# A three-stage vision tower on one core: first pair loaded in four parts, dispatch's first turn reordered, and waits between the weight low parts

## The chip, the cores and the metric

The kernel runs on one core of one Trainium2 chip. The number to compare is the time of one execution in microseconds (us), the median of three runs. The engines are TensorE (PE; its weight loads are listed as PEld), VectorE (DVE), ScalarE (ACT), GpSimd (POOL) and SyncE (SP, which here only issues transfers). They run their own instruction streams and meet at semaphores.

## The reference, cut to what matters

```python
def reference(x, W, Wk, Wq, Wv, Wlr, blr, Ws, bs, gate_w, gate_b, w1, w2, w3):   # names shortened
    # tokenizer: 16-sample patches with step 8 over time, real FFT, one product
    xp = jnp.pad(x, ((0, 0), (0, 0), (0, 8), (0, 0)), mode='edge')      # x is (16, 64, 128, 64)
    patches = jnp.transpose(xp[:, :, idx, :], (0, 4, 2, 3, 1))
    xf = jnp.fft.rfft(patches, axis=-2, norm='ortho')
    h = (jnp.concatenate([xf.real..., xf.imag...], axis=-1) @ W.T).reshape(B, V * N, -1)
    # attention: one gradient step of a two-layer memory over all tokens, then a read with the new weights
    keys, queries, values = ln(h) @ Wk, ln(h) @ Wq, ln(h) @ Wv
    gWs, gbs = jax.grad(loss_fn)((Ws, bs))
    h = h + _lmm(adamw_step(Ws, gWs), adamw_step(bs, gbs), queries)
    # experts: 16 experts, the two likeliest of each token
    logits = jnp.einsum('bsd,de->bse', ln(h), gate_w) + gate_b
    ...
    hidden = jax.nn.silu(h1) * h2
    return h + jnp.einsum('bseo,bse->bso', jnp.einsum('bseh,eho->bseo', hidden, w3), dispatch)
```

There are 16 samples of 1024 tokens with 64 features, 16,384 tokens in all. The FFT and the tokenizer's product are folded into one small matrix M, made on the chip.

## The kernel before

The program has three phases, each a block that ends with a barrier of all engines.

**Phase A, tokens and gradients.** Eight pairs of samples are worked on one after the other. A pair's input (x, with one row of overlap) lies in a buffer `xb` that has two halves and no second copy: the transfer for a half of the next pair is issued when TensorE has finished the tokenizer's products on that half (`s_tok[half]`, L252 to L257). SP issues everything in order: first the constants `cst` (128 by 1204 numbers), then the tokenizer's weights twice, then the two halves of the first pair. TensorE first makes M from `cst` and the weights (L461), DVE copies it out (L355), and then `stage1(half)` (L449) runs 16 products of 512 columns, two sample halves side by side, into the bank `tok`. For the first pair both halves are done before anything else; for later pairs these products are dealt out as fillers between the steps of the pair before, after a list (`FIRST_ORDER` for the first pair: two transposes `t_h`, then seven fillers, then the transposes `t_x` of the normalised tokens, and so on).

**Phase B, dispatch.** The memory is updated, and then eight turns of one pair each compute the final tokens `T`, centre and normalise them, form the gate's logits (TensorE L1074), pick two experts for every token and count them (DVE L913 to L938), rank them by two small products on TensorE (L1079, L1080), and write the slot numbers (DVE L962). POOL then sends the 16 tiles of a turn to memory with 16 indirect transfers (L711), 128 in all. In a turn TensorE also works for the next pair: `z_0`, `z_1x`, `z_1s` (L1022, L1025, L1040) and the sums `t_kept`, `t_query`, `t_rest` (L1046, L1051, L1057). ScalarE's order in a turn is: next tokens (L729), next first silu (L733), squares (L738), copies of the transposed tokens (L748), high parts (L753), kept parts (L743), next second silu, a part of the expert weights (L758), tanh of the difference (L762). At the end DVE makes the table for phase C and then the low parts of the expert weights, `w12l = w12 - w12h`, in eight operations of 128 by 512 (L1016), each behind a wait on ScalarE's high part that has been met for long.

**Phase C, experts.** Two passes over 144 tiles: SP loads rows, TensorE, ScalarE and DVE run the expert, POOL sends the rows on (L1259) or to the output (L1263).

Of the kernel before, what the change touches and what calls it, by code (L numbers as in the profile page):

```python
# [4 lines left out]
F32 = mybir.dt.float32  # L5
# [13 lines left out]
G = 2  # L19
# [32 lines left out]
_CONST = dict(ident=128, fold=128, tri=128, ids=2 * NT, mask=REGIONS * 2 * NT, keys=NE, first=REGIONS,  # L52
              incl=REGIONS, tile=NTILES, expert=PICKS, origin=PICKS, dft=OG * LEN)
CONST_AT, CONST_N = {}, 0
for _name, _n in _CONST.items():
    CONST_AT[_name] = (CONST_N, CONST_N + _n)
    CONST_N += _n

# [118 lines left out]
def phase_a(nc, ctx, sb, sem, ps, const, env):  # L177
# [8 lines left out]
    with ExitStack() as a:  # L186
# [32 lines left out]
        x_in = [sem("x_in0"), sem("x_in1")]  # L219
        s_tok = [sem("s_tok0"), sem("s_tok1")]  # L220
# [8 lines left out]
        def load_half(q, it, half):  # L229
            for g in range(G):  # L230
                b = it * G + g
                n = SLOTS if half == 0 else SLOTS - 1
                for rp in range(RP):
                    q.dma_start(xb[rp * C:(rp + 1) * C, half, g, 0:n, :],
                                x_rows[bass.ds(b, 1), rp, :, half * 8:half * 8 + n, :]).then_inc(x_in[half], 16)
                    if half == 1:
                        q.dma_start(xb[rp * C:(rp + 1) * C, half, g, n, :].rearrange("p (q v) -> p q v", q=Q),
                                    x_last[bass.ds(b, 1), T - 1, :, :].rearrange("a c v -> c a v").to_broadcast([C, Q, V])
                                    ).then_inc(x_in[half], 16)

        per_half = [16 * G * RP, 32 * G * RP]

        with nc.Block() as block:  # L243

            @block.sync
            def _(sp):
                sp.dma_start(cst[:, :], consts[:, :]).then_inc(c_in, 16)
# [91 lines left out]
            def _(dve):  # L339
# [98 lines left out]
                turns(dve, turn)  # L438

            @block.tensor  # L440
            def _(pe):
# [14 lines left out]

                pe.wait_ge(c_in, 16)
# [25 lines left out]
                def body(it, k, kt, more):  # L483
# [99 lines left out]
                    def fills():  # L583

                        for half in range(2):
                            pe.wait_ge(x_in[half], (it + 2) * per_half[half])
                            yield from stage1(half)
# [29 lines left out]
def phase_b(nc, ctx, sb, sem, ps, const, env):  # L617
# [9 lines left out]
    with ExitStack() as a:  # L627
# [29 lines left out]
        queried, q_in, par_in = sem("g_query"), sem("g_q_in"), sem("g_par")  # L657
# [17 lines left out]
        with nc.Block() as block:  # L675
# [49 lines left out]
            def _(act):  # L725
# [9 lines left out]
                def turn(it, two_turns, r, more):  # L735
# [40 lines left out]
                    for c in range(2):  # L776
                        next_token(c)
                    for c in range(2):
                        next_first(c)
                    for c in range(2):  # L780
                        square(c)
                    for c in range(2):
                        transposed(c)
                    for c in range(2):
                        high(c)
# [776 lines left out]
```

## Time and profile before

| | us |
|---|---|
| median of three runs (932.01 to 932.86) | 932.77 |
| the profiled execution's own time | 931.38 |
| its span | 929.6 |

| engine | busy us | share of the span |
|---|---|---|
| PE | 674.8 | 73% |
| PEld | 446.2 | 48% |
| DVE | 436.7 | 47% |
| ACT | 358.1 | 39% |
| POOL | 417.6 | 45% |

By the timeline phase A takes the first 310 us, phase B the stretch from there to 522 us, phase C the rest. Busy shares are averages over three phases that have different limits, so what a change is worth is read at its place. In the rows, "[3.51 <-DMA xb]" behind an instruction is how long its engine was idle before it and what ended that; "issue" means that the profile shows nothing it waited for. A time such as "1.98" with "x4" is the stretch of four merged instructions.

### The profile page before, as it was taken

Reading aid. Unit: us, or ns where it says so; the run is one execution under the profiler, and the core shown is the slowest. Engines: PE = TensorE matmul, PEld = TensorE weight load, DVE = VectorE, ACT = ScalarE, POOL = GpSimd, SP = SyncE. Lnnn points to the kernel's source line nnn. Section 1 sums busy time; section 2 is a strip of 40 time slices with the busy share of each in tenths; the row PEclk is TensorE's granted clock in tenths of the full one; section 3 lists DMA queues with packets and bytes.
Section 4 is the critical chain, followed back from the end, with each engine's and each line's share of the span. In section 5 each row is a group of like instructions: output and inputs, shape, how many; then the busy total and the mean of one; then the engine's idle time right before and its main releaser. Section 6 shows DMA issues by size and latency. Waiting matters only on the chain. (4 is left out here: it accounts for less than half of the span.)

```text
span 929.6 us, 16130 instructions
## 1 busy us (share of the span) xinstructions
PE 674.8 (73%) x4427; PEld 446.2 (48%) x4428; DVE 436.7 (47%) x998; ACT 358.1 (39%) x789; POOL 417.6 (45%) x433
## 2 busy tenths in 40 slices
PE   3789999999986988987731387767762687776760
PEld 2224434434442655665530276656652566665660
DVE  1155765665576289998884033323231232332330
ACT  0044435345443455433320154444441354444430
POOL 2000000000000007777777267777777277777774
PEclk9999999999997999999955599899896798899985
DMA  9996778966900662222221345555451433434320
GB/s 179 195 186 111 138 125 143 183 125 123 178 1 1 106 158 79 76 77 76 77 79 65 105 130 161 162 149 164 145 159 47 127 96 94 113 95 111 94 76 6
DMA packets 118036, 104.96 MB, mean 113 GB/s; under 512 B 27390, under 2 KB 111813, under 8 KB 118008
## 3 DMA queue, kind: packets, MB, share of 16 engines
q1 hardware_dynamic: 99400, 74.26, 39.4%
q0 software_dynamic: 17808, 30.19, 9.6%
q10 hardware_dynamic: 800, 0.16, 0.2%
q8 instruction: 14, 0.23, 0.1%
q14 instruction: 14, 0.11, 0.0%
HBM read 70.96 MB, written 35.61 MB: 115 GB/s over the span
## 5 line engine op out<-in xcount | busy, mean ns | idle before, releaser
L1259 POOL DMA_INDIRECT routed_rows<-cx x143 | 139.5, 976 | 62.1 <-issue 39.6
L1263 POOL DMA_INDIRECT out_dram<-cx x143 | 140.4, 982 | 59.0 <-issue 41.1
L711 POOL DMA_INDIRECT routed_rows<-rows x128 | 131.5, 1027 | 76.6 <-issue 74.5
L1378 DVE TENSOR_TENSOR chid<-cgl,ch 128x512 f32<-128x512 f32 (+1 forms) x74 | 49.8, 672 | 193.2 <-ACT cgl L1302 193.0
L1431 PE MATMUL ct<-cst,cx 128*128 128x128 f32 x288 | 50.6, 300 | 121.7 <-DMA cx<-routed_rows 121.4
L702 POOL MEMSET nW<- 128x256 f32 x1 | 0.3, 311 | 304.2 <-POOLq L243 304.2
L449 PE MATMUL tok<-xb,M 128*64 128x512 f32 x512 | 122.9, 615 | 11.9 <-DMA xb<-in_x_dram 11.9
L1450 PE MATMUL cyp<-w3s,chT 128*128 x576 | 93.7, 311 | 10.3 <-issue 6.1
L1302 ACT ACTIVATE cgl<-ch,cx 128x128 f32<-128x128 f32 x288 | 82.3, 368 | 46.5 <-PE ch L1439 46.0
L1431 PEld LDWEIGHTS ct<-cst,cx 128*128 128x128 f32 x288 | 32.8, 148 | 133.7 <-DMA cx<-routed_rows 133.6
L1450 PEld LDWEIGHTS cyp<-w3s,chT 128*128 128x128 f32 x576 | 79.4, 213 | 25.7 <-issue 25.4
L1438 PE MATMUL ch<-w12h,cxT 128*128 x288 | 86.5, 329 | 4.5 <-issue 2.9
L1439 PE MATMUL ch<-w12l,cxT 128*128 x288 | 77.6, 297 | 0.0
L1369 DVE TENSOR_TENSOR cwy<-cyp,cx 128x256 f32<-128x256 f32 (+1 forms) x74 | 30.8, 416 | 99.4 <-PE cyp L1450 99.2
L449 PEld LDWEIGHTS tok<-xb,M 128*64 128x64 f32 x512 | 33.9, 140 | 90.8 <-issue 83.4
L1347 ACT COPY chT<-ct 128x512 f32<-128x512 f32 x70 | 41.1, 587 | 92.3 <-PE ct L1444 92.3
L1438 PEld LDWEIGHTS ch<-w12h,cxT 128*128 128x128 f32 x288 | 60.4, 210 | 11.8 <-issue 11.2
L1439 PEld LDWEIGHTS ch<-w12l,cxT 128*128 128x128 f32 x288 | 60.3, 209 | 0.0
L1444 PE MATMUL ct<-cst,chid 128*128 128x128 f32 x288 | 52.0, 308 | 8.7 <-DVE chid L1378 8.6
L1357 ACT CAST cxT<-ct 128x512 fp32r<-128x512 f32 x66 | 38.9, 590 | 47.1 <-PE ct L1431 47.0
L292 ACT COPY hT<-tok 128x512 f32<-128x512 f32 x16 | 9.4, 586 | 95.6 <-PE tok L449 95.6
L1444 PEld LDWEIGHTS ct<-cst,chid 128*128 128x128 f32 x288 | 38.5, 160 | 13.8 <-DVE chid L1378 13.6
(226 smaller groups left out, 1119.6 us busy)
## 6 DMA issues: line engine op xcount, KB each, us to landing
cx<-routed_rows SPq DMA_DIRECT2D x288, 99.0 KB, 2.0
xb<-in_x_dram SPq DMA_DIRECT2D x32, 576.0 KB, 9.5
xb<-in_x_dram SPq DMA_DIRECT2D x32, 512.0 KB, 9.4
routed_rows<-pad SPq DMA_DIRECT2D x2, 1683.0 KB, 17.5
routed_rows<-cx POOLq DMA_INDIRECT x143
out_dram<-cx POOLq DMA_INDIRECT x143
xb<-in_x_dram SPq DMA_DIRECT2D x32, 64.0 KB, 9.1
w<-in_L_ffn_w_dram SPq DMA_DIRECT2D x4, 512.0 KB, 9.9
```

The costliest lines, as they stand in the source:

```text
L449: last = pe.matmul(S[half][g * D:(g + 1) * D, :].rearrange("p (m v) -> p m v", v=V), M[:, hh, q, :], xb[:, half, g, hh:hh + 8, q * V:(q + ...
L711: pool.indirect_dma_start(out=xs[0], out_offset=bass.IndirectOffsetOnAxis(ap=rows[r][:, t, SLOT:SLOT + 1].bitcast(U32), axis=0), in_=rows[ ...
L1259: pool.indirect_dma_start(out=xs[1], out_offset=bass.IndirectOffsetOnAxis(ap=xt[j][:, t, NEXT:NEXT + 1].bitcast(U32), axis=0), in_=xt[j][: ...
L1263: pool.indirect_dma_start(out=out_rows, out_offset=bass.IndirectOffsetOnAxis(ap=xt[j][:, t, ID:ID + 1].bitcast(U32), axis=0), in_=xt[j][:, ...
L1302: last = act.activation(gl[:, k, t * HID:(t + 1) * HID], HP[k][:, t, 0:HID], ACT.Silu, scale=xt[at.j][:, t, ROOT:ROOT + 1])
L1347: act.copy(hT[:, at.j % 2, :], T2B[:, :]).then_inc(s["hT"], 1)
L1378: return dve.tensor_tensor(hid[:, k, :].rearrange("p (t h) -> p t h", h=HID)[:, ts, :], gl[:, k, :].rearrange("p (t h) -> p t h", h=HID)[: ...
L1431: mm = pe.transpose(T1B[:, t * 128:(t + 1) * 128], xt[at.j][:, t, 0:2 * D], ident)
L1438: pe.matmul(HP[k][:, t, :], lhs, w12h_f[:, bass.ds(cols[t], 2 * HID)], start=True, stop=False)
L1439: mm = pe.matmul(HP[k][:, t, :], lhs, w12l_f[:, bass.ds(cols[t], 2 * HID)], start=False, stop=True)
L1444: mm = pe.transpose(T2B[:, t * 128:(t + 1) * 128], hid[:, at.j % 2, t * 128:(t + 1) * 128], ident)
L1450: mm = pe.matmul(YP[k][:, t, :], hT[:, k, t * 128:(t + 1) * 128], w3s[:, bass.ds(cols[t], 128)], start=True, stop=True)
```

## The change

Four things change.

1. The constants are cut in two: `ident` and `dft` (192 columns) go first, the other 1012 columns go behind the first pair's input, with a semaphore of their own that DVE waits for at the end of phase A.
2. The first pair's halves are each loaded in two parts (slots 0 to 4 and 5 to 8), with a semaphore each, and `stage1_part` runs 16 products of 256 columns on each part. The loop's waits on `x_in` count one pair less.
3. In the first turn of the dispatch (`begins(it)`), TensorE does `t_x` and `logits` ahead of the next pair's `z_0` and `z_1x`, and ScalarE does squares, transposed copies and high parts ahead of the next pair's tokens and first silu. The first turns are written out ahead of the loops, and the wait on `wq_in` moves behind the logits.
4. Each low part of the expert weights increments `w_low`, and the next one waits for it.

The start of SP's queue in the kernel before; `cst` are the constants, `X` holds the tokenizer's weights, `xb` is the input:

```order
L247 DMA cst<-in_consts_dram 128x1204
L249 DMA X<-in_L_tok_W_dram 72x16x64 x2
L234 DMA xb<-in_x_dram 64x9x256 x4
L234 DMA xb<-in_x_dram 64x8x256
L237 DMA xb<-in_x_dram 64x4x64
```

And in the kernel after:

```order
L256 DMA cst<-in_consts_dram 128x192
L258 DMA X<-in_L_tok_W_dram 72x16x64 x2
L238 DMA xb<-in_x_dram 64x5x256 x4
L238 DMA xb<-in_x_dram 64x4x256 x4
L238 DMA xb<-in_x_dram 64x5x256 x4
L238 DMA xb<-in_x_dram 64x3x256
L241 DMA xb<-in_x_dram 64x4x64
```

The same bytes of input follow in the same order, cut at other places; 1012 of the 1204 columns of constants have left the head of the queue and stand behind the last of these.

TensorE in the first turn of the dispatch, before; `bxt` are the centred tokens, `bgate` the logits, `nWq` the folded new weights, `brank` the ranks:

```order
L1022 MATMUL bxz<-bx,nWq 128x512 [waits b_x]
L1063 ISA
L1067 MATMUL bxz<-cst,bxt 128x128 [waits b_s0,b_v]
L1067 MATMUL bxz<-cst,bxt 128x128 x3
L1063 REGISTER_ALU
L1067 MATMUL bxz<-cst,bxt 128x128 [waits b_s0,b_v]
L1067 MATMUL bxz<-cst,bxt 128x128 x3
L1025 MATMUL bz<-bx,nWq 128x512 x2
L1071 ISA
L1074 MATMUL bgate<-wg,bx 128x32 [waits b_x2T]
```

And after:

```order
L1105 MATMUL bxz<-cst,bxt 128x128 [waits b_v,b_zero,b_gate_in]
L1105 MATMUL bxz<-cst,bxt 128x128 x3
L1105 MATMUL bxz<-cst,bxt 128x128 [waits b_v]
L1105 MATMUL bxz<-cst,bxt 128x128 x3
L1112 MATMUL bgate<-wg,bx 128x32 [waits b_x2T]
L1112 MATMUL bgate<-wg,bx 128x32 x3
L1112 MATMUL bgate<-wg,bx 128x32 [waits b_x2T]
L1112 MATMUL bgate<-wg,bx 128x32 x3
L1060 MATMUL bxz<-bx,nWq 128x512 [waits b_x,g_wq]
L1060 MATMUL bxz<-bx,nWq 128x512 [waits b_x]
L1063 MATMUL bz<-bx,nWq 128x512 x2
```

The transposes no longer wait for the next pair's first silu (`b_s0`), and the four products with `nWq` stand behind the logits; what follows (L1040 and on, the ranks last but for one sum) keeps its order.

ScalarE in the same turn, before:

```order
L733 ACTIVATE bs<-bxz,nb 128x512 [waits b_z0]
L737 ISA
L738 ACTIVATE bsq<-bxt 128x512 [waits b_v]
L737 REGISTER_ALU
L738 ACTIVATE bsq<-bxt 128x512 [waits b_v]
L748 COPY bx<-bxz 128x512 [waits b_Tx] x2
L751 REGISTER_ALU
L753 CAST rows<-bxt 128x8x64 [waits b_v,b_free0] x2
L743 COPY rows<-bt 128x8x64 [waits b_free0,b_T] x2
```

And after:

```order
L843 COPY nWq<-bgate 128x256 [waits g_fold]
L760 ACTIVATE bsq<-bxt 128x512 [waits b_v]
L770 COPY bx<-bxz 128x512 [waits b_Tx]
L760 ACTIVATE bsq<-bxt 128x512 [waits b_v]
L770 COPY bx<-bxz 128x512 [waits b_Tx]
L775 CAST rows<-bxt 128x8x64 [waits b_v,b_free0] x2
L751 COPY bx<-X 128x512 [waits b_T] x2
L755 ACTIVATE bs<-bxz,nb 128x512 [waits b_z0] x2
L765 COPY rows<-bt 128x8x64 [waits b_free0,b_T] x2
```

The two squares and the two transposed copies are interleaved and stand right behind the copy of `nWq`; the next pair's tokens and silu come after the high parts. The diff, cut to its core:

```diff
-_CONST = dict(ident=128, fold=128, tri=128, ids=2 * NT, mask=REGIONS * 2 * NT, keys=NE, first=REGIONS,
-              incl=REGIONS, tile=NTILES, expert=PICKS, origin=PICKS, dft=OG * LEN)
+_CONST = dict(ident=128, dft=OG * LEN, fold=128, tri=128, ids=2 * NT, mask=REGIONS * 2 * NT, keys=NE, first=REGIONS,
+              incl=REGIONS, tile=NTILES, expert=PICKS, origin=PICKS)
...
-                load_half(sp, 0, 0)
-                load_half(sp, 0, 1)
+                for half in range(2):
+                    for part, (first, end) in enumerate(((0, PART), (PART, SLOTS))):
+                        load_slots(sp, 0, half, first, end, x_part[half][part])
+                sp.dma_start(cst[:, EARLY_N:CONST_N], consts[:, EARLY_N:CONST_N]).then_inc(c_rest, 16)
...
+                def stage1_part(half, ms):
+                    for hh in range(2):
+                        for q in range(Q):
+                            for g in range(G):
+                                last = pe.matmul(S[half][g * D:(g + 1) * D, :].rearrange("p (m v) -> p m v", v=V)[:, ms, :], M[:, hh, q, :],
+                                                 xb[:, half, g, hh + ms.start:hh + ms.stop, q * V:(q + 1) * V],
+                                                 start=(hh == 0 and q == 0), stop=(hh == 1 and q == Q - 1))
+                    if ms.stop == 8:
+                        last.then_inc(s_tok[half], 1)
...
-                    pe.wait_ge(x_in[half], per_half[half])
-                    for _ in stage1(half):
-                        pass
+                    for part in range(2):
+                        pe.wait_ge(x_part[half][part], per_part[half][part])
+                        stage1_part(half, slice(part * 4, part * 4 + 4))
...
+                    if begins(it):
+                        for c in range(2):
+                            square(c)
+                            transposed(c)
+                        for c in range(2):
+                            high(c)
+                        for c in range(2):
+                            next_token(c)
+                        for c in range(2):
+                            next_first(c)
...
+                    if begins(it):
+                        for c in range(2):
+                            t_x(c)
+                        for c in range(2):
+                            logits(c)
+                        pe.wait_ge(wq_in, 2)
...
                     dve.wait_ge(s["w_hi"], e // 2 + 1)
-                    dve.tensor_tensor(w12l[:, e:e + 2, :], w12[:, e:e + 2, :], w12h[:, e:e + 2, :].bitcast(F32), ALU.subtract)
+                    if e:
+                        dve.wait_ge(w_low, e // 2)
+                    dve.tensor_tensor(w12l[:, e:e + 2, :], w12[:, e:e + 2, :], w12h[:, e:e + 2, :].bitcast(F32), ALU.subtract
+                                      ).then_inc(w_low, 1)
```

## Rows read from the trace of the kernel before

**Rows 1.** The page, sections 2 and 5: share of the DMA engines, POOL's sends.

```profile
DMA  9996778966900662222221345555451433434320
...
L711 POOL DMA_INDIRECT routed_rows<-rows x128 | 131.5, 1027 | 76.6 <-issue 74.5
```

**Rows 2.** Windows: stretch; PE, PEld, DVE, ACT, POOL busy; PEclk, DMA share, GB/s.

```profile
30.00:32.00 2.00, 2.00 (x12) 0.55 (x8) 0.00 (x0) 0.00 (x0) 0.00 (x0) 1.00 1.07 177
32.00:34.00 2.00, 0.63 (x4) 0.20 (x2) 0.69 (x3) 0.58 (x1) 0.00 (x0) 1.00 0.81 129
...
46.00:48.00 2.00, 0.00 (x0) 0.00 (x0) 1.91 (x5) 1.23 (x2) 0.00 (x0) 0.90 1.16 202
48.00:50.00 2.00, 1.93 (x6) 0.69 (x8) 1.76 (x9) 0.00 (x0) 0.00 (x0) 0.50 1.19 207
50.00:52.00 2.00, 2.00 (x10) 0.59 (x8) 1.86 (x6) 0.00 (x0) 0.00 (x0) 0.75 1.20 191
```

**Rows 3.** Timeline of phase A's start: start us, duration us, engine, line, operation.

```profile
17.53 0.99 DVE L355 COPY M<-tok 64x128 f32<-64x128 f32 x4 [2.42 <-PE tok L461]
...
23.31 8.95 PE L449 MATMUL tok<-xb,M 128*64 128x512 f32 x32 [5.81 <-DMA xb<-in_x_dram]
...
35.23 7.09 PE L449 MATMUL tok<-xb,M 128*64 128x512 f32 x32 [2.60 <-DMA xb<-in_x_dram]
...
43.47 1.09 PE L480 MATMUL chain<-cst,hT 128*128 128x128 f32 x8 [0.52 <-DVE wkq L369]
...
48.07 7.66 PE L449 MATMUL tok<-xb,M 128*64 128x512 f32 x28 [3.51 <-DMA xb<-in_x_dram]
...
55.66 1.10 PE L480 MATMUL chain<-cst,xt 128*128 128x128 f32 x8
```

**Rows 4.** Timeline of the dispatch's first turn, up to the first send.

```profile
325.63 0.37 ACT L810 COPY nWq<-bgate 128x256 f32<-128x256 f32 x1 [4.21 <-PE bgate L1128]
...
326.02 0.69 DVE L889 SCALAR_TENSOR_TENSOR bxt<-bm,bt 128x512 f32<-128x512 f32 x1
326.58 1.98 PE L1022 MATMUL bxz<-bx,nWq 128*128 128x512 f32 x4 [0.99 <-ACT bx L729]
...
329.19 1.14 ACT L738 ACTIVATE bsq<-bxt 128x512 f32<-128x512 f32 x2
...
331.15 0.17 DVE L897 TENSOR_SCALAR bvar<-bv 128x16 f32<-128x16 f32 x1
...
333.32 1.96 PE L1040 MATMUL bz<-bs,nW 128*128 128x512 f32 x4
...
339.52 1.05 PE L1051 MATMUL bt<-wkq,bx 128*128 128x128 f32 x8
...
342.64 0.19 PE L1079 MATMUL brank<-cnt,tri 128*128 128x32 bf16 x1 [2.07 <-DVE cnt L938]
...
347.18 1.01 POOL L711 DMA_INDIRECT routed_rows<-rows  x1 [36.30 <-issue]
```

**Rows 5.** Timeline: the second turn's slots are ready; the 17th send starts.

```profile
365.30 0.28 DVE L962 CAST rows<-bslotf 128x32 uint32<-128x32 f32 x1
...
368.42 0.96 POOL L711 DMA_INDIRECT routed_rows<-rows  x1 [0.30 <-issue]
```

**Rows 6.** Timeline of the third turn: one send and DVE's operations beside it.

```profile
382.62 0.68 DVE L955 TENSOR_TENSOR bSL<-bSC,bbase 128x512 f32<-128x512 f32 x1
...
383.33 0.69 DVE L957 TENSOR_TENSOR bSL<-bSL,bOH 128x512 f32<-128x512 f32 x1
...
382.78 1.35 POOL L711 DMA_INDIRECT routed_rows<-rows  x1 [0.30 <-issue]
```

**Rows 7.** Timeline around the weights' low parts, and phase C's first load.

```profile
495.12 0.96 POOL L711 DMA_INDIRECT routed_rows<-rows  x1 [0.30 <-issue]
...
495.58 4.89 DVE L1016 TENSOR_TENSOR w12l<-w,w12h 128x512 fp32r<-128x512 f32 x8
498.02 3.29 POOL L711 DMA_INDIRECT routed_rows<-rows  x1 [1.94 <-issue]
501.61 0.96 POOL L711 DMA_INDIRECT routed_rows<-rows  x1 [0.30 <-issue]
...
523.36 33.78 SPq L1243 DMA_DIRECT2D cx<-routed_rows  x36
```

More of the change, by code:

```diff
@@ L57 @@
     CONST_N += _n
+EARLY_N = CONST_AT["dft"][1]
 def constants():
@@ L219, in phase_a @@
         x_in = [sem("x_in0"), sem("x_in1")]
+        x_part = [[sem(f"x_part{half}{part}") for part in range(2)] for half in range(2)]
+        c_rest = sem("c_rest")
         s_tok = [sem("s_tok0"), sem("s_tok1")]
@@ L774, in next_token @@
                             fetch(it + 1, c, it * 2 + (c + 1))
[L776 to L785, printed above, removed]
+                    if begins(it):
[8 more added lines that the diff above has]
+                            next_first(c)
+                    else:
+                        for c in range(2):
+                            next_token(c)
+                        for c in range(2):
+                            next_first(c)
+                        for c in range(2):
+                            square(c)
+                        for c in range(2):
+                            transposed(c)
+                        for c in range(2):
+                            high(c)
                     for c in range(2):
@@ L810, in _ @@
                 act.copy(nWq[:, :, :], GB[:, 0:256].rearrange("p (l n) -> p l n", l=2)).then_inc(wq_in, 1)
-                with act.Fori(0, PAIRS // 2 - 1, 1) as two_turns:
+                turn(0, 0, 0, True)
+                turn(1, 0, 1, True)
+                with act.Fori(1, PAIRS // 2 - 1, 1) as two_turns:
                     for r in range(2):
@@ L1063, in t_x @@
                         pe.wait_ge(s["v"], reached(it, "xc", c))
-                        if more:
+                        if more and not begins(it):
                             pe.wait_ge(s["s0"], (it + 1) * 2 + (c + 1))
@@ L1088, in turn @@
                             z_0(it + 1, c)
-                    for c in range(2):
-                        t_x(c)
+                    if not begins(it):
+                        for c in range(2):
+                            t_x(c)
                     if more:
@@ L1093, in turn @@
                             z_1x(c)
-                    for c in range(2):
-                        logits(c)
+                    if not begins(it):
+                        for c in range(2):
+                            logits(c)
                     if more:
@@ L1130, in _ @@
                 pe.wait_ge(z, 3)
-                pe.wait_ge(wq_in, 2)
-                with pe.Fori(0, PAIRS - 1, 1) as it:
+                turn(0, True)
+                with pe.Fori(1, PAIRS - 1, 1) as it:
                     turn(it, True)
@@ L1149, with begins @@
 K = len(STEPS)
+def begins(it):
+    return isinstance(it, int) and it == 0
 def reached(it, name, c=0):
```

26 lines of the change are left out of this document (17 added, 9 removed).

## Prediction

> **What bounds the kernel now.** I read the page first, for what limits each phase, then the windows and the timeline at the four places that the change touches.
>
> The page's DMA line stands at 9 over the first three slices of 23 us and falls to 6 and 7 behind them [rows 1]: the start of phase A moves bytes as fast as it can, the steady state does not. The windows confirm it: around 46 to 52 us the DMA engines are full at 191 to 207 GB/s, and the only slack on the way there is the stretch 30 to 34 us at 177 and 129 GB/s [rows 2]. TensorE waits three times for input: 5.81 us before the first half, 2.60 us before the second, 3.51 us before the next pair's first half at 48.07 us [rows 3].
>
> Phase B is read from POOL. Its 128 sends are busy 131.5 us and have 76.6 us of idle before them, of which 36.30 us precede the first one [rows 1, 4]. The rest, 40.3 us over 127 gaps, is 0.32 us each, its own issue, so from 347.18 us on POOL runs back to back, 0.96 + 0.30 = 1.26 us a send. In the second turn the slots are ready at 365.58 us and the 17th send starts only at 368.42 us: DVE is ahead by 2.84 us [rows 5]. So phase B ends with POOL: what counts is when its first send starts and what makes a send longer. One place does: beside the weights' low parts [rows 7].
>
> **The change part by part.**
>
> *A, start of phase A.* 1012 of 1204 columns leave the queue's head, 518 of 616 KB (4 bytes by 128 rows). At the stretch's 200 GB/s [rows 2] that is 2.6 us for M and for all input of the first pair. The first half lands at 23.3 - 2.6 = 20.7 us; its first part, 5 of 9 slots of 2.36 MB (four transfers of 64 by 9 by 256 numbers), 5 us ahead of that, at 15.7 us, about when M is copied out (18.52 - 2.6 = 15.9 us). The first 16 short products then hide under the second part's transfer. If the pace is the first half's (8.95 us for a half, 4.5 us a part), the first half is done at about 25.3 instead of 32.26 us, and the second, whose last part lands near 32.6 us and needs 3.5 us, at 36.1 instead of 42.3 us. The transposes at 43.47 us move to about 38.
>
> What is late next is the input of the second pair. The list puts seven fillers, which need it, between those transposes and the next ones at 55.66 us, and it lands at 48.07 us [rows 3]. Ahead of it the queue carries the same bytes as before, the late constants too. Earlier issue (25 instead of 32 us) can only close the hole between 30 and 34 us: 4 us at 200 GB/s less what the rows show, 188 KB or 0.9 us at most; the queue caught up part of it behind, so I take 0.5. Against that stands TensorE's clock. At 46 to 52 us the granted clock is 0.90, 0.50, 0.75 [rows 2], so part of the 7.66 us of fillers ran at the 1.2 GHz level; after the 5.81 us of idleness the first half took 8.95 against 7.09 us for the second, 1.9 us more [rows 3]. The fillers are 28 of such 32 instructions, 6.2 us at the second half's pace, and took 1.5 us more. The idleness before them grows from 3.5 to some 9 us; if they then pay the first half's 1.9 us, 0.4 us are lost, and I charge 0.3. Sum: 0.5 - 0.3 = 0.2 us gained. Bounds: 0.9 us gained; 0.4 lost, if the hole gives nothing. The extra weight loads of the short products lie in the shade of transfers. The wait for the late constants stands at the end of phase A, some 270 us after they land: nothing.
>
> *B, first turn of the dispatch.* Before, ScalarE goes from the copy of nWq (end 326.00) over two token copies and two silu to the squares at 329.19 us, though the centred tokens are there at 326.71 [rows 4]. Now the first square starts at 326.05, the first copy at 326.6, the second square behind 326.71 at 327.17 (0.57 us an operation, half of 1.14), done 327.8; with DVE's 0.7 us for the second sum the variance starts at 328.55 instead of 331.15 us: 2.6 us earlier. The logits end near 329.4 and are not late. All of DVE up to the counts moves by 2.6 us, and TensorE's ranks could run at 342.64 - 2.6 = 340.04 us.
>
> But the ranks stand behind the next pair's work. The token copies now come after six operations of 0.57 us, at 329.45, so z_0 starts at 330.1 us; four products at 0.86 us (1.98 us is two and a tail of 0.26) put z_1s at 333.5 against 333.32, and what ended at 339.52 + 1.05 = 340.57 us ends at 340.75 [rows 4]. The ranks run there: 342.64 - 340.75 = 1.9 us gained, and the first send with them, at 345.3. The second turn's DVE work follows with its slack of 2.84 us, so all 128 sends move. Bounds: 2.6 us if the ranks slip in sooner; 0, if TensorE, idle around 329.5, came back at the lower level and paid the 1.9 us that the first half of phase A paid.
>
> *W, low parts.* Eight operations without a gap, 4.89 us, 0.61 each. The send after 495.12 should start at 496.38 and the one behind it at 497.65. They start at 498.02 and (the next) at 501.61 us: 3.96 us lost, and the send ends (501.31) 0.84 us after DVE does (500.47) [rows 7]. In a turn, a send of 382.78 us that starts inside one operation of two inputs ends at 384.13, which is 0.83 us after that operation's end (383.30), although the next one starts 0.03 us later and runs to 384.02 [rows 6]. There the two are chained by a semaphore, as the low parts are now: a gap of 0.03 us was enough for the send to pass. With a step of 0.71 us (rows 6: 382.62 to 383.33) the eight take 5.7 us, each send beside them is held to the end of the operation in which it starts and then needs 0.83 us. From 496.38: held to 497.0, done 497.8; 498.1, held to 498.4, done 499.2; 499.5, 499.85, 500.7; 501.0, 501.3, 502.1; the next starts at 502.4 instead of 501.4. Loss 1.0 us; as the phase between the two can be another, I take 1.3, and a gain of 2.7. Bounds: 3.5 gained (hardly any hold); 0.9 lost, if POOL gets through no gap and the stretch is 5.7 instead of 4.89.
>
> The row first: of eight operations back to back, none let a send finish [rows 7]. The Trainium skill (SBUF — State Buffer, section SBUF: two separate sides) says that VectorE and GpSimd take the shared port pair whole, one instruction at a time, and the other is blocked for that instruction. By that every one of the seven borders was an opening already, and waits would bring nothing.
>
> *Sum.* 0.2 + 1.9 + 2.7 = 4.8 us. Nothing lies between POOL's last send and the first load of phase C at 523.36 us that changes, and phase C starts that much earlier, alike inside. Against the profiled execution: 931.38 - 4.8 = 926.6 us, span 924.8. The median is 1.4 us above the profiled one: 932.77 - 4.8 = 928.0 us.
>
> **The rivals.**
> 1. *The waits bring nothing* (W = 0): 932.77 - 2.1 = 930.7 us. For it: the send that began at 498.02 did so at a border of two operations, so borders are passable in part. Against: rows 6.
> 2. *B stays hidden.* If in the second turn DVE loses its 2.84 us, POOL waits for slots and only W and A are left: 929.9 us. Against: the reordered work is the next pair's, and it ends only 0.2 us later than before.
> 3. *The start pays in full.* If the second pair's input is limited by how late it is issued and not by bytes, the transposes' 5.4 us pass on: 932.77 - 10.0 = 922.8 us. Against: 191 to 207 GB/s up to 48 us.
> 4. *Slower: TensorE's clock in the first turn.* If TensorE falls to 1.2 GHz in the new idleness near 329.5 us and stays there through the 10.6 us of work up to the ranks (330.1 to 340.75), the ranks come at 351.3, 8.7 us later than before, and with A and W 5.8 us are lost: 938.6 us. The kernel is slower than before once more than 4.8 us of that work run at half pace, since each adds its own length. Against: the fillers and the first half, after pauses of 3.51 and 5.81 us, paid 1.5 and 1.9 us [rows 3], and here the pause is under 1 us.
> 5. *The change does not do what it says*: the transposed copies come before TensorE's transposes are done. They wait at most 0.1 us by the times above; inside B's range.
>
> **How the numbers follow.** Forecast 0.55, rival 1 0.19, rival 2 0.12, rival 3 0.06, rival 4 0.05, others 0.03. The range: with A 0.9, B 2.6 and W 3.5 it would be 925.8; I go to 925.5 for a part of rival 3. The high end takes in rivals 1 and 2, and B at 1.5 with nothing from A and W: 931.3. A measurement of this kernel tells about 0.2% (1.9 us) from none, that is below 930.9 us: the forecast, rivals 2 and 3 and a good half of rival 1 are faster, 0.81; the other part of rival 1 and a few mishaps are the same, 0.14; slower 0.05.
>
> **What would show it.** In the profile after: the first half's products start near 16 us and the first transposes near 38, but the fillers still wait for input at 47 to 48 us, and the transposes of 55.66 us move by less than 1 us. The variance of the first turn is 2.6 us earlier relative to the phase's start, the ranks 1.9, with TensorE instead of DVE late there, the first send 1.9. Beside the low parts no send is longer than 1.6 us, and four sends start there where one did. Wrong if the fillers start before 46 us, if a send still takes 3 us beside the low parts, or if a send waits for DVE in the second turn.

## The result, and the profile after

The changed kernel takes 924.56 us (median of 5 runs, 923.89 to 927.5), the kernel before 932.77 us in runs beside it: 0.9919 of the time, interval 0.9902 to 0.9937, or 7.6 us less (5.9 to 9.1); the two medians themselves are 8.2 us apart. 928.0 us were predicted, with a range down to 925.5. The direction was right, the size too small, and the time lies below the range.

The profiled execution after took 924.56 us, with a span of 922.7 us (before 929.6). Two lines of its page, DMA in 40 slices and the sends of the dispatch:

```profile
DMA  9995868967900582222222445555541533333320
L733 POOL DMA_INDIRECT routed_rows<-rows x128 | 130.3, 1018 | 74.0 <-issue 72.2
```

Against [rows 1] the sends are 1.2 us less busy and have 2.6 us less idle in front of and between them. Where the 6.9 us of span come from, by the starts of five things in the two timelines:

| | before | after | gained up to there | so in this stretch |
|---|---|---|---|---|
| POOL starts phase B (`nW`) | 310.04 | 308.54 | 1.50 | A: 1.50 (predicted 0.2) |
| first send | 347.18 | 343.06 | 4.12 | B: 2.62 (1.9) |
| last send | 518.05 | 512.70 | 5.35 | W and the sends: 1.23 (2.7) |
| first load of phase C | 523.36 | 518.00 | 5.36 | 0.01 (0) |
| end of the span | 929.6 | 922.7 | 6.90 | phase C: 1.54 (0) |

The last term isn't the change's: from its first load to the end of the span phase C lasted 404.7 (this profile) to 406.5 us in all 16 profiles of this study, in no order that goes with an edit. So the gain came from elsewhere than foretold: A and B brought more, W less.

**The start of phase A**, in the timeline of the kernel after (start, duration, engine, line, operation, idle before and what ended it):

```profile
15.30 0.99 DVE L366 COPY M<-tok 64x128 f32<-64x128 f32 x4 [2.42 <-PE tok L483]
16.35 8.50 PE L473 MATMUL tok<-xb,M 128*64 128x256 f32 x64 [1.08 <-DVE M L366]
25.27 3.67 PE L473 MATMUL tok<-xb,M 128*64 128x256 f32 x32
31.57 5.36 PE L473 MATMUL tok<-xb,M 128*64 128x256 f32 x32 [2.62 <-DMA xb<-in_x_dram]
38.08 1.09 PE L502 MATMUL chain<-cst,hT 128*128 128x128 f32 x8 [0.52 <-DVE wkq L380]
45.56 8.36 PE L461 MATMUL tok<-xb,M 128*64 128x512 f32 x28 [6.39 <-DMA xb<-in_x_dram]
53.85 1.09 PE L502 MATMUL chain<-cst,xt 128*128 128x128 f32 x8
```

The first half runs at 16.35 and the transposes at 38.08 us, as foretold. But the second pair's input lands at 45.56 us instead of 48.07 [rows 3]. The fillers then take 8.36 instead of 7.66 us, at a granted clock of 0.74 instead of 0.81, so 0.7 of the 2.5 us are lost again. That this comes from the longer idleness (6.39 instead of 3.51 us) is not shown: over the 16 profiles the fillers take 6.23 to 9.17 us in no order that follows it. The run low_only, with phase A as before, and low_psum, with phase A as after:

```profile
47.70 9.16 PE L449 MATMUL tok<-xb,M 128*64 128x512 f32 x28 [3.64 <-DMA xb<-in_x_dram]
45.03 7.77 PE L461 MATMUL tok<-xb,M 128*64 128x512 f32 x28 [7.75 <-DMA xb<-in_x_dram]
```

**The first turn of the dispatch** after; subtract another 1.50 us from [rows 4] before comparing:

```profile
324.39 0.63 ACT L760 ACTIVATE bsq<-bxt 128x512 f32<-128x512 f32 x1
324.92 0.58 ACT L770 COPY bx<-bxz 128x512 f32<-128x512 f32 x1
326.45 1.14 ACT L775 CAST rows<-bxt 128x512 fp32r<-128x512 f32 x2
326.78 0.17 DVE L932 TENSOR_SCALAR bvar<-bv 128x16 f32<-128x16 f32 x1
327.49 1.14 ACT L751 COPY bx<-X 128x512 f32<-128x512 f32 x2
328.25 1.96 PE L1060 MATMUL bxz<-bx,nWq 128*128 128x512 f32 x4 [0.57 <-ACT bx L751]
331.76 1.88 PE L1078 MATMUL bz<-bs,nW 128*128 128x512 f32 x4
337.87 1.05 PE L1089 MATMUL bt<-wkq,bx 128*128 128x128 f32 x8
338.05 0.19 DVE L973 CAST cnt<-bSC 128x32 bf16<-128x32 f32 x1
338.76 0.18 PE L1117 MATMUL brank<-cnt,tri 128*128 128x32 bf16 x1
343.06 1.01 POOL L733 DMA_INDIRECT routed_rows<-rows  x1 [33.69 <-issue]
```

The counts are ready at 338.24 us and the ranks run at 338.76, when TensorE gets to them: TensorE is late now, as predicted.

**Beside the low parts** after:

```profile
490.42 0.96 POOL L733 DMA_INDIRECT routed_rows<-rows  x1 [0.30 <-issue]
490.88 6.31 DVE L1053 TENSOR_TENSOR w12l<-w,w12h 128x512 fp32r<-128x512 f32 x8
491.68 0.96 POOL L733 DMA_INDIRECT routed_rows<-rows  x1 [0.30 <-issue]
494.59 1.04 POOL L733 DMA_INDIRECT routed_rows<-rows  x1 [1.94 <-issue]
495.93 1.29 POOL L733 DMA_INDIRECT routed_rows<-rows  x1 [0.30 <-issue]
497.52 0.96 POOL L733 DMA_INDIRECT routed_rows<-rows  x1 [0.30 <-issue]
```

The send of 3.29 us in [rows 7] is gone. The pause of 1.94 us before it is not. Three sends start beside the low parts where one did; four were foretold, and the pause takes the place of the fourth.

### The profile page after: what moved, and what is told of

Its sections match the earlier page's. It is cut to its first block and busy times, and to the rows that moved or that the text cites. A ratio compares the mean times of both kernels' runs of the same rounds, so it can differ in the third digit from the quotient of the medians.

```text
span 922.7 us, 16242 instructions
## 1 busy us (share of the span) xinstructions
PE 674.8 (73%) x4491; PEld 449.1 (49%) x4492; DVE 437.2 (47%) x998; ACT 357.9 (39%) x789; POOL 416.1 (45%) x433
## 5 line engine op out<-in xcount | busy, mean ns | idle before, releaser
L461 PE MATMUL tok<-xb,M 128*64 128x512 f32 x448 | 107.5, 612 | 6.4 <-DMA xb<-in_x_dram 6.4
L461 PEld LDWEIGHTS tok<-xb,M 128*64 128x64 f32 x448 | 28.9, 138 | 76.3 <-issue 69.7
```

The lines of the kernel that those rows point to most:

```text
L461: last = pe.matmul(S[half][g * D:(g + 1) * D, :].rearrange("p (m v) -> p m v", v=V), M[:, hh, q, :], xb[:, half, g, hh:hh + 8, q * V:(q + ...
```

## Experiments

All ratios are to the kernel before, in runs on the same chip.

**One part of the change at a time.** Four kernels from the one before.

```diff
# const_only
+                sp.dma_start(cst[:, 0:EARLY_N], consts[:, 0:EARLY_N]).then_inc(c_in, 16)
...
+                sp.dma_start(cst[:, EARLY_N:CONST_N], consts[:, EARLY_N:CONST_N]).then_inc(c_rest, 16)
# parts_only
+                        load_slots(sp, 0, half, first, end, x_part[half][part])
+                        stage1_part(half, slice(part * 4, part * 4 + 4))
# turn_only
+                    if begins(it):   # t_x and logits, squares to high parts, come first
# low_only
+                        dve.wait_ge(w_low, e // 2)
```

> The kernel before with the constants cut in two, nothing else. Theory 1 (the bytes ahead of the second pair's input set the start, and its rate is a given): M and the first half come about 2 us earlier, the fillers that wait for the second pair's input start at 47.5 to 48.1 us as before (48.07), phase B starts within 0.5 us of 310.0, the kernel is the same (0 to 0.5 us faster). Theory 2 (a late issue of the second pair's input costs more than the hole of 0.5 us): the fillers start 1.5 us or more earlier and the kernel gains 1 us or more.

> The kernel before with the first pair in four parts, constants whole, nothing else. Theory 1 (the smaller transfers run at a higher rate: after the change the windows of 14 to 32 us show 223 GB/s on the mean where before they show 197): while the parts are moved the rate is 215 to 230 GB/s here too, the fillers start at 45.3 to 46.5 us, phase B starts 1 to 2 us before 310.0, the kernel gains 1 to 2 us. Theory 2 (the rate was higher because the large constants left the head of the queue): the rate stays at 197 to 205 and the fillers start at 47 to 48 us, gain under 0.7 us.

> The kernel before with the first dispatch turn reordered, nothing else. Theory 1: the first send starts 2.6 us earlier (344.6 instead of 347.18), no send waits for DVE later, 0.3 to 0.7 us are given back as sends meet DVE's two-input operations in another phase, and the kernel gains 1.9 to 2.6 us. Theory 2 (the gain in the profile of the changed kernel is kept by its other parts): the first send is 2.6 us earlier but the last send less than 1 us.

> The kernel before with the waits between the low parts, nothing else. Theory 1: the send of 3.29 us becomes two of 1.0 to 1.4 us, but the pause of 1.94 us ahead of it stays, since the changed kernel shows it ahead of the same send (the 114th) although the low parts lie elsewhere beside it; the last send starts 1.7 to 2.3 us earlier. Theory 2 (the pause belongs to the low parts too and goes when they leave gaps of another phase): the last send is 3 us or more earlier.

| | ratio | interval | gain, us | in the profile |
|---|---|---|---|---|
| const_only | 1.0003 | 0.9990 to 1.0016 | -0.3 | phase B starts 307.49 |
| parts_only | 0.9984 | 0.9973 to 0.9996 | 1.5 | phase B starts 309.01 |
| turn_only | 0.9965 | 0.9951 to 0.9978 | 3.3 | phase B's start to first send 34.50 (before 37.14) |
| low_only | 0.9967 | 0.9955 to 0.9979 | 3.1 | first send to last 169.25 (before 170.87) |

The single gains add up to 7.6 us, what the whole change brings. Each is uncertain by 1 us or more, so this shows no sign that the parts help or hinder one another, and no more. B is clean: from phase B's start to the first send pass 37.13 to 37.15 us in all kernels with the old order, 34.50 to 34.54 with the new one, 2.6 us. A is small and noisy. The kernels with phase A as before start phase B at 310.04, 309.63 and 309.62 us (before, turn_only, low_only), those with phase A as after at 308.54, 307.18 and 309.79 us (after, low_psum, low_end): the means are 1.3 us apart, but a single profile says little to the microsecond.

The constants alone brought no time clear of noise (at most 0.9 us by the interval). Their profile shows more than that: the hole between 30 and 36 us is gone (237 GB/s, before 177), the fillers start as early as in the whole change, as theory 2 had it, and phase B starts 2.1 to 2.6 us early. It is a profile of the fastest of 12 executions, and the others don't bear it out.

```profile
30.00:36.00 6.00, 4.45 (x22) 1.61 (x24) 0.03 (x1) 0.00 (x0) 0.00 (x0) 1.00 1.10 237
45.56 9.17 PE L453 MATMUL tok<-xb,M 128*64 128x512 f32 x28 [4.68 <-DMA xb<-in_x_dram]
```

**The constants within the change.**

```diff
-                sp.dma_start(cst[:, 0:EARLY_N], consts[:, 0:EARLY_N]).then_inc(c_in, 16)
+                sp.dma_start(cst[:, :], consts[:, :]).then_inc(c_in, 16)
```

> The changed kernel with the constants loaded whole and first again; the four parts of the first pair's input, the dispatch's first turn and the waits between the low parts stay. Theory 1 (the gains of the parts of the change simply add; cutting the constants alone was worth 0.3 us in its timing, interval -0.9 to 1.5): 924.7 to 925.6 us, and in the profile M's products start 2 to 2.5 us later (near 10.5 us), while the fillers still start before 46.8 us, because the four parts have raised the rate of the transfers. Theory 2 (in the combination the constants matter, since with the input cut in parts the chain from M on sets when the second pair's input is issued): 926.5 to 927 us, fillers at 47.3 us or later.

Measured: 925.16 us (925.0 to 925.88), 0.9924 (0.9904 to 0.9943). TensorE begins M at 10.27 us, 2.1 us later than after, and the fillers still start at 45.48 us. Theory 1: within the change the four parts are enough for the early input. They aren't needed for it in every execution (const_only), and not every execution with them has it: parts_only, with the same phase A as this run, starts its fillers at 47.14 us. By timing only the parts gain anything clear of noise.

**What raises the rate.** At every start of the fillers the DMA engines have moved about the same: 8.99 MB before, 9.07 after, 8.73 to 9.20 in the 14 other profiles. So the start of the fillers is about 9 MB over the mean rate up to there: 187 GB/s before, 199 after. The windows of the two kernels (time, then busy time and count of each engine, granted clock, DMA share, GB/s), before:

```profile
12.00:18.00 6.00, 5.49 (x26) 5.30 (x25) 1.45 (x6) 0.00 (x0) 0.00 (x0) 1.00 1.14 204
18.00:24.00 6.00, 0.69 (x2) 0.32 (x4) 1.06 (x6) 0.00 (x0) 0.00 (x0) 1.00 1.15 200
24.00:30.00 6.00, 6.00 (x24) 2.04 (x22) 0.00 (x0) 0.00 (x0) 0.00 (x0) 1.00 1.18 197
30.00:36.00 6.00, 3.40 (x18) 1.09 (x16) 0.69 (x3) 0.58 (x1) 0.00 (x0) 1.00 0.98 177
```

and after:

```profile
12.00:18.00 6.00, 4.92 (x24) 4.08 (x25) 2.40 (x11) 0.00 (x0) 0.00 (x0) 1.00 1.14 224
18.00:24.00 6.00, 6.00 (x52) 3.81 (x50) 0.00 (x0) 0.00 (x0) 0.00 (x0) 1.00 1.14 219
24.00:30.00 6.00, 4.89 (x42) 2.69 (x38) 0.69 (x3) 0.58 (x1) 0.00 (x0) 1.00 1.18 218
```

The DMA share is the same, the GB/s are not: a full queue isn't a fixed rate. Each transfer goes to 64 partitions, 0 to 63 or 64 to 127 (`rp`). The next kernels change size, order, or both.

```diff
# halves_in_a_row (from before): order g, rp becomes rp, g
+            for rp in range(RP):
+                for g in range(G):
# cut_in_place (from before): same order, each transfer in two
+                    for first, end in ((0, 5), (5, n)):
# order_only (from before): three slots of all four groups, then the next three
+          for first, end in ((0, 3), (3, 6), (6, SLOTS)):
+            for g in range(G):
+                for rp in range(RP):
```

> The kernel before with one order changed: the four transfers of a half of a pair go first both to partitions 0 to 63 and then both to partitions 64 to 127, instead of taking turns. Sizes and bytes are the same. Theory 1 (only the size of a transfer counts for its rate): 197 to 203 GB/s from 12 to 30 us as in the kernel before, first half's products at 23.3 us +-0.3. Theory 2 (transfers to the two partition halves overlap at their borders, and smaller ones do so more finely): the rate falls to 180 to 190 GB/s, and the first half's products start 1 to 2 us later, near 25 us.

> The kernel before with each transfer of input cut in two (slots 0 to 4 and the rest) where it stands: order of bytes, waits and the constants stay. Theory 1 (the size of the transfers sets their rate): 212 to 222 GB/s from 12 to 30 us against 199 to 201 in the three kernels that leave the loads alone, and 5.8 MB or more moved by 30 us (5.5 to 5.76). Theory 2 (the rate rose because parts of all four groups of partitions are asked for in turn, in finer steps): 198 to 203 GB/s.

> The kernel before with the order of its input transfers changed and nothing else: for every pair each half is asked for as slots 0 to 2 of all four groups (two sample pairs on partitions 0 to 63 and 64 to 127 in turn), then slots 3 to 5, then the rest. Constants, products, waits and dispatch are those of before. Theory 1 (what raises the rate is that neighbouring transfers take turns between the two partition halves in finer steps; with 18, 9, 5 and 3 slots in a row on one half the kernels so far show 177, 189 to 195, 199 to 220 and 243 GB/s from 30 to 44 us): 220 GB/s or more from 12 to 30 us and 225 or more from 30 to 44 us, where the hole that the products leave allows it; the fillers start at about 9.05 MB over a mean of 200 to 205 GB/s, 44.1 to 45.3 us instead of 46.9 to 48.1, and the time is 1.5 to 3 us below before (ratio 0.9968 to 0.9984). Theory 2 (the gain needs the earlier products, which free the buffer earlier): rate at most 205 GB/s from 30 to 44 us, fillers at 46.5 us or later, the same time within 1 us.

Measured: halves_in_a_row 934.62 us and cut_in_place 931.33 us, one run each, which as times say nothing; in the profile the first moves 195 GB/s from 12 to 30 us and starts the first half at 24.61 us, between its two theories; order_only 927.59 us (925.61 to 930.26), 0.9943 (0.9926 to 0.9960), 5.3 us less than before with this edit alone. Windows of cut_in_place:

```profile
12.00:18.00 6.00, 5.95 (x28) 5.76 (x27) 0.99 (x5) 0.00 (x0) 0.00 (x0) 1.00 1.13 202
18.00:24.00 6.00, 0.17 (x2) 0.20 (x4) 1.51 (x7) 0.00 (x0) 0.00 (x0) 1.00 1.15 205
```

and of order_only:

```profile
12.00:18.00 6.00, 5.38 (x26) 5.19 (x25) 1.55 (x7) 0.00 (x0) 0.00 (x0) 1.00 1.14 249
18.00:24.00 6.00, 2.67 (x8) 0.95 (x10) 0.96 (x5) 0.00 (x0) 0.00 (x0) 1.00 1.13 250
30.00:36.00 6.00, 6.00 (x30) 1.98 (x28) 0.69 (x3) 0.58 (x1) 0.00 (x0) 1.00 0.47 130
36.00:42.00 6.00, 3.78 (x20) 1.59 (x16) 2.12 (x5) 1.66 (x3) 0.00 (x0) 1.00 1.06 233
```

Transfers of 5 and 4 slots in the old order change nothing (202 to 205); the same sizes in turns of 5 and 4 slots bring 214 GB/s (parts_only) to 220 (no_const) from 12 to 30 us, so there it is the order. Turns of 3 slots bring 250, some 25% more than before. Sorted by how many slots in a row go to one half, from 12 to 30 us: 18 give 195 GB/s (one profile), 9 give 199 to 203 (five), 5 and 4 give 214 to 228 (eight). Only halves_in_a_row leaves the sizes alone and changes the turns between the halves of the partitions and nothing else, and it moved 5 GB/s less than before, in one profile; order_only changes size and order together, and 3 slots in the old order were not run. So that the turns and not the smaller pieces bring the step from 220 to 250 is likely, not shown. The 250 are read from 12 to 24 us: from 28 to 32 us the queue runs empty (52 GB/s), because the first pair's products haven't freed the buffer: the transfers for the second pair are issued from 30.86 us on. There, and only there, earlier products would pay. The fillers start at 44.08 us, at the edge of the forecast of 44.1 to 45.3; phase B starts at 305.82 us, 3.9 us before the mean of the kernels that leave phase A alone, and the time gained, 5.3 us (3.7 to 6.9), is more than the 1.5 to 3 us expected. Why is open.

The Trainium skill (SBUF — State Buffer, section Door 1: The DMA port swizzle) says that partitions 0 to 63 reach 8 of the 16 ports and gives about 218 GB/s as their ceiling; the 195 to 203 GB/s of the coarse orders stay below it. The Trainium skill (SBUF — State Buffer, section "Can I just issue two DMAs to hit both halves?") says that transfers to the two halves serialize, with 6% gained. Here turns of 197 KB (3 slots) went at 250 GB/s, some 25% over turns of 590 KB and over that ceiling. The measurement decides: more than one half's ceiling flowed, from which I infer that the two halves overlap.

**The finer order in the loop and at the start.**

```diff
# loop_parts (from after)
+            load_slots(q, it, half, 0, PART, x_in[half])
+            load_slots(q, it, half, PART, SLOTS, x_in[half])
# best3 (from after, with low_end below): 0 to 3, 3 to 6, 6 to SLOTS
# best4 (from best3), the first pair's parts:
+                        load_slots(sp, 0, half, first, first + 2, x_part[half][part])
+                        load_slots(sp, 0, half, first + 2, end, x_part[half][part])
```

> The changed kernel with the loads of every pair, not only the first, cut in two (slots 0 to 4 and 5 to 8) and counted on the same semaphore. Theory 1 (smaller transfers go at a higher rate, 214 to 220 against 200 GB/s from 12 to 30 us in the runs so far): the rate from 32 to 46 us is higher than in the changed kernel, the fillers start 0.5 to 1 us earlier (44.6 to 45.1 us), and since later pairs wait little for input the time falls by 0.3 to 1 us, 923.6 to 924.3 us. Theory 2 (the rate was higher because each half was asked for in parts at the very start of the queue, size has no part in it): rate and fillers as in the changed kernel (45.6 us, +-0.5), 924.6 us +-0.5. Theory 3 (twice as many transfers cost more to issue): later loads land later, up to 2 us slower.

> As the run with both edits, but the input of the second and all later pairs in three parts of three slots instead of two. Theory 1 (the smaller, the faster): 220 to 230 GB/s from 32 to 44 us against 211 to 228 with two parts, fillers 0.3 to 0.8 us earlier (44.4 to 44.8 us), time 0 to 0.8 us below the run with two. Theory 2 (two parts have reached what the memory gives, or the cost of issuing the transfers takes over): fillers at 45.1 us or later, the same time or up to 1 us more.

> As the run with three parts for later pairs, and the first pair's four parts each asked for in two pieces (2 and 3, 2 and 2 slots of every group) on the same semaphores. Theory 1 (finer turns between the partition halves, more rate): 235 to 245 GB/s from 12 to 30 us instead of 216, the fillers 1 to 1.5 us earlier (42.4 to 42.9 us), and 0.5 to 1.2 us below that run's 922.57 us. Theory 2 (at the start issuing the transfers limits): 216 to 225 GB/s there, fillers at 43.9 us +-0.3, the same time.

| | us (range) | ratio (interval) | GB/s 36 to 42 | fillers start |
|---|---|---|---|---|
| after | 924.56 (923.89 to 927.5) | 0.9919 (0.9902 to 0.9937) | 203 | 45.56 |
| loop_parts | 923.78 (922.44 to 924.66) | 0.9902 (0.9878 to 0.9925) | 226 | 45.11 |
| best3 | 922.57 (920.97 to 924.47) | 0.9896 (0.9876 to 0.9915) | 242 | 43.90 |
| best4 | 920.60 (919.82 to 921.57) | 0.9869 (0.9852 to 0.9885) | 245 | 41.81 |

The rate follows the step each time. best4 moves 260 and 250 GB/s from 12 to 24 us; behind that its queue runs empty too (137 from 24 to 30, so 216 over the whole stretch, not the 235 to 245 expected). It is faster than both kernels: its interval lies wholly below that of the changed kernel, by 0.5%. For loop_parts and best3 alone the intervals overlap. Its rows:

```profile
12.00:18.00 6.00, 4.91 (x25) 4.15 (x26) 2.51 (x11) 0.00 (x0) 0.00 (x0) 1.00 1.09 260
18.00:24.00 6.00, 6.00 (x44) 3.62 (x42) 0.00 (x0) 0.00 (x0) 0.00 (x0) 1.00 1.07 250
36.00:42.00 6.00, 0.19 (x2) 0.19 (x4) 5.53 (x17) 1.59 (x3) 0.00 (x0) 0.69 1.00 245
```

**What holds the sends.** turn_only shows the hold without waits: eight low parts, a send begun beside them, and the next one.

```profile
491.98 4.88 DVE L1029 TENSOR_TENSOR w12l<-w,w12h 128x512 fp32r<-128x512 f32 x8
492.77 4.93 POOL L711 DMA_INDIRECT routed_rows<-rows  x1 [0.30 <-issue]
498.01 0.96 POOL L711 DMA_INDIRECT routed_rows<-rows  x1 [0.30 <-issue]
```

No pause here, and the same 3.97 us lost. Two kernels take causes away. low_psum gives each low part one input from PSUM (the banks that TensorE writes) instead of two from SBUF (where the other tiles lie); its low parts wait for ScalarE's copies instead of for one another. low_end moves the low parts out of the sends' way.

```diff
# low_psum (from after)
+                    act.copy(TB[e // 2 % 2][:, :].rearrange("p (e n) -> p e n", e=2), w12h[:, e:e + 2, :].bitcast(F32)).then_inc(w_ps, 1)
...
-                    dve.tensor_tensor(w12l[:, e:e + 2, :], w12[:, e:e + 2, :], w12h[:, e:e + 2, :].bitcast(F32), ALU.subtract
+                    dve.tensor_tensor(w12l[:, e:e + 2, :], w12[:, e:e + 2, :],
+                                      TB[e // 2 % 2][:, :].rearrange("p (e n) -> p e n", e=2), ALU.subtract
# low_end (from after): four low parts here, four at the start of phase C
+                pool.sem_inc(w_low, 1)            # POOL, behind its last send
+                dve.wait_ge(w_low, 1)
+                for e in range(0, NE // 2, 2):
```

> The changed kernel, but each low part reads the high part from PSUM instead of SBUF: ScalarE copies the high parts there in four pieces behind its last turn, with 128 by 512 numbers each, and VectorE waits for them instead of for its own last low part. So each low part has one input in SBUF. Theory 1 (a send is held by a VectorE operation that reads two inputs from SBUF, which is what cost 2.05 us of POOL's time in the changed kernel's profile): no send beside the low parts is longer than 1.0 us, from the first send to the last it is 167.3 to 168.0 us instead of 169.6, and the time is 922.3 to 923.3 us. Theory 2 (any VectorE operation holds the sends, whatever it reads): one or two sends of 1.3 us or a pause of 1 to 2 us remain, 169.3 to 170 us from first to last, 924.6 us +-0.6.

> The changed kernel, but no low part is made beside a send: VectorE waits until POOL has issued its last send of the dispatch, makes four low parts while the sends land (4.3 us pass between the last send's end and the first load of the experts' phase), and the other four at the start of that phase, before TensorE's first product there. Theory 1 (all time that POOL loses there, 2.05 us in the changed kernel, comes from the low parts, the pause of 1.9 us with no long send too): no send over 1.0 us and no pause over 0.4 us after the 100th send; from the first send to the last it is 167.3 to 168.0 us (four kernels with waits: 169.25 to 169.83); the time is 1.5 to 2 us below the changed kernel, 922.6 to 923.1 us. Theory 2 (the pause belongs to POOL, for example to the place of its 114th send, and only long sends come from the low parts): the pause of 1.9 us is still there, 169.2 to 169.6 us from first to last, 924.2 to 924.8 us.

> Two edits on the changed kernel at once: every pair's input loaded in two parts as in the run on that, and the low parts at the end of the dispatch and the start of the experts' phase as in the run beside this one. If both bring what they should (0.8 and 1.5 to 2 us): 921.8 to 922.4 us. If the first's 0.8 us were noise and the second works: 922.6 to 923.1 us. If neither: 924.6 us.

low_psum: 925.07 us (922.14 to 927.64), 0.9924 (0.9901 to 0.9947). low_end: 924.57 us (922.25 to 925.5), 0.9908 (0.9889 to 0.9927). best2: 923.82 us, 0.9902 (0.9884 to 0.9920), the same as loop_parts without the moved low parts. low_psum:

```profile
489.57 5.46 DVE L1058 TENSOR_TENSOR w12l<-w,bt 128x512 fp32r<-128x512 f32 x8
489.80 0.96 POOL L733 DMA_INDIRECT routed_rows<-rows  x1 [0.30 <-issue]
492.69 0.96 POOL L733 DMA_INDIRECT routed_rows<-rows  x1 [1.93 <-issue]
493.96 0.96 POOL L733 DMA_INDIRECT routed_rows<-rows  x1 [0.30 <-issue]
```

low_end:

```profile
492.43 0.96 POOL L733 DMA_INDIRECT routed_rows<-rows  x1 [0.30 <-issue]
495.33 0.96 POOL L733 DMA_INDIRECT routed_rows<-rows  x1 [1.95 <-issue]
502.04 2.49 DVE L1053 TENSOR_TENSOR w12l<-w,w12h 128x512 fp32r<-128x512 f32 x4 [10.36 <-POOLq L743]
502.91 1.25 POOL L733 DMA_INDIRECT routed_rows<-rows  x1 [0.30 <-issue]
```

Two things follow. With one input in PSUM no send beside the low parts is longer than 0.96 us, though they follow one another more closely than after (5.46 us for eight instead of 6.31): the long sends there come from operations with two SBUF inputs. And the pause of 1.94 us, before the 114th send, stands in low_end with no low part within 6 us: it doesn't come from them. It ends 2.89 to 2.97 us after the start of the 113th send in all twelve kernels that show it, also where that send was lengthened (low_only: 1.29 us and 1.60 of idle; no_const: 1.48 and 1.43). It costs 1.94 - 0.30 = 1.64 us. In the four others (const_only, parts_only, turn_only, halves_in_a_row) the 113th send itself is held for 4.91 to 5.51 us, and the pause isn't seen. My two theories for low_psum and low_end were each half right: the first on the long sends, the second on the pause, and on the time, which shows no gain. So the waits had already recovered nearly all that could be: of 3.97 us lost before, 1.64 are the pause, 2.33 the low parts'; after, 0.08 + 0.33 = 0.41 are left of them.

The trace also showed that POOL's program runs ahead of its sends: in low_end the semaphore increment behind the 128th send released VectorE at 502.04 us, when nine sends had still to start. So the low parts weren't behind the last send, as intended, though clear of the pause.

## Why the prediction was wrong, step by step

**A, predicted 0.2 us, measured 1.5 in the profiled pair.** Right: M, first half and transposes as worked out, and the fillers still wait for input, not for the products. The step that failed is "the queue carries the same bytes" at a rate taken as given, 200 GB/s, from which the hole between 30 and 34 us was the only possible gain, 0.9 us at most. The bytes were the same (9 MB), the rate was not: 220 instead of 200 GB/s from 12 to 30 us, 208 instead of 193 from 30 to 44. The first is the order in which the four parts make the two partition halves take turns. In the second the hole closed too, and in const_only it closed for more than the bound (237 instead of 177 GB/s over 6 us are 0.36 MB, not 0.19). I had taken the rate of a full queue for a limit of the memory. The prediction's own sign of being wrong, fillers before 46 us, came true (45.56), and the transposes behind them moved by 1.81 us where less than 1 was foretold. The charge for the clock (0.3 us) rested on an idleness of 9 us; it was 6.39, and no relation of the fillers' length to it shows. What the gain is to the microsecond stays open: 1.5 us by the pair, 1.3 by the means of three profiles each, 1.5 (0.4 to 2.5) by the timing of parts_only.

**B, predicted 1.9, measured 2.62 to 2.64 us.** Mechanism, order and the engine that is late were right, all terms were somewhat long. ScalarE's operations stood 0.53 and 0.52 us apart (324.39 to 324.92; two casts from 326.45 to 327.49), not 0.57: token copies at 327.49 instead of 329.45 - 1.50 = 327.95 us, variance at 326.78 instead of 327.05, ranks at 338.76 instead of 339.25. The last 0.24 us come behind them: from the ranks to the first send pass 4.30 instead of 4.54 us, since VectorE, no longer late, has done its small operations by then. The upper bound of 2.6 us was the outcome, and I had set it as if the ranks had to slip in sooner.

**W, predicted 2.7, measured about 2.0 us in the profiles.** The step that failed is the reading of [rows 7]: all 3.96 us lost there were put down to the low parts. 1.64 of it were POOL's pause, which no wait removes. The model of the hold was otherwise too dark: I left 1.3 us of hold, and 0.41 remained (1.92 us gained in that place). The distance between low parts is 0.80, not 0.71 us. Rival 1, that waits bring nothing, is refuted. From first to last send the seven kernels without waits take 170.87 to 172.52 us, mean 171.54, the four with the waits alone 169.25 to 169.83, mean 169.58: 1.96 us. The timing of low_only, 3.1 us (2.0 to 4.2), has it at its lower end. In the profiled pair only 1.23 appear, since 0.69 us were lost on the sends up to the 108th, from 4.12 down to 3.43 us of lead.

**The sum.** 1.5 + 2.6 + 2.0 = 6.1 us where 4.8 stood; 7.6 (5.9 to 9.1) were timed. 6.1 us alone would have ended at 926.7 us, inside the range, so the steps above explain why 4.8 was too small, and not that the time left the range. The rest is not located: it may be noise, as 6.1 lies in the interval, and the 1.5 us of the profiled difference in phase C, which the change doesn't touch, stand for chance in that pair. A's error of 1.3 us and W's of 0.7 in the other direction cancelled in part, which was luck. Of the range, the bound that a mechanism of the kernel broke is A's 0.9 us. Rival 3 (the start pays in full) was judged by 191 to 207 GB/s up to 48 us, that is by the same error: at 250 GB/s the time at which the buffer comes free does begin to count. Rivals 2 and 4 stayed away: no send waits for VectorE in the second turn, and TensorE paid nothing in the first (1.96 us for the four products, before 1.98).

## What to carry to other kernels

A queue that is busy all the time is not at a rate that is fixed: where a change cuts or reorders transfers, ask which partitions follow one another, and try small pieces that take turns between partitions 0 to 63 and 64 to 127. Before a stall is put down to its neighbour, subtract what stands there anyway: a pause in front of the long send and the long send itself had two causes. And where several small terms are each bounded from rows, the bound that needs most doubt is the one that rests on "nothing else changes".

## What was not expected of the hardware

- Transfers of 64 partitions by 3 KB in finer turns moved 250 GB/s, the same bytes in turns of 9 KB a partition 200 to 204 GB/s, at an equal busy share of the DMA engines (1.13 to 1.15).
- Four low parts with two SBUF inputs back to back and without waits held a send begun 0.87 or 0.88 us into them to only 1.25 us, in all four kernels that have them there, while eight such operations held one to their end (4.93 us). Why a border lets a send through in one case and not in the other is open; the waits are a safe way.
- POOL's pause of 1.64 us above its issue time at the 114th of 128 sends came at the same place in all twelve kernels in which the send before it was not held for 4.9 us or more. Its cause is open.
